# A gated layer moved into the wait for gathered rows: positional part in two turns, gated parts of batches 0 and 1 ahead of the last batch

## The chip, the core and the metric

The kernel runs on one core of a Trainium2 chip. The metric is device time in microseconds (us) of one execution. The core has TensorE (PE, matmuls and transposes), VectorE (DVE), ScalarE (ACT), GpSimd (POOL) and SyncE (SP, which here only starts plain DMAs). Engines run their own instruction lists and meet through semaphores.

## The reference, cut to what matters

An audio tower over 4 batches. Each batch has 750 inputs, hence T = 735 positions of width 64. Layers 0 to 3 follow one another, and each is a residual attention-like part and a residual feed-forward part:

```python
h = tok(x)                                 # 16-tap convolution
h = h + mamba(ln(h))                       # forward and backward scans
h = h + product_keys(ln(h))                # 8 heads, top 16 of 4096 keys: rows gathered from a table
h = h + state_space(ln(h)); h = h + moe_top2(...)
h = h + window_attention(ln(h)); h = h + moe_capacity(ln(h))   # capacity counted over all batches, in order
h = h + gated_attention(ln(h)); h = h + moe_top2(ln(h))
```

The gated attention is what the change moves:

```python
patch = softmax(q @ k.T * scale)                    # per batch and head
pos = softmax(rel @ Wpos.T + bpos)                  # of the distances alone, the same for every batch
attn = (1 - g) * patch + g * pos; attn = attn / attn.sum(-1)
out = attn @ v
```

## The kernel before, in words

Positions lie in NT = 6 tiles of 128 partitions. The whole program is one list of stages; each engine runs its share of a stage and then waits until all engines are through with it (`joined`), so stages follow one another strictly. Within a stage the engines work as a pipeline over units, such as a tile and a head.

For each batch there is a `front` (convolution, norm, Mamba), a `choose` (norm and `topk`, which writes the indices and weights of 16 rows for each position and head), and a `back` (product-key attention, state space, experts, window attention, experts, and `gated_value`, which keeps the hidden values in `hall` and the gated layer's v in `vall`). The positional part computes the second softmax times v for all four batches at once: its matmuls take 32 columns, 4 batches by 8. A gated part then does the rest of the last layer for one batch and stores it.

Beside this runs the fetch of table rows. GpSimd goes through 4 x 48 gathers in order (tile and head), each of 16 indirect DMAs of one row for each partition, into a ring of 3 buffers (`SLOTS`). It waits for the indices of a tile (`chosen`) and for a free buffer (`used`). ScalarE multiplies the landed rows with their weights (L322, 16 activations in 4 groups), VectorE adds them up in 4 steps (L348, the last in L351 into `kv`, which also frees the buffer). These scales and adds are written into the instruction lists of whatever stage is going on: `plan` runs through the stages' `length`s when the program is built, gives each gather a due time 20.5 us (`STEP`) after the one before, and `scales` and `adds`, called at many points of a stage, put in what is due. A stage that calls neither takes none. `kv` can take rows of the next batch once `pk_project` of the batch before has read it.

`swap(c, b)` ends the wait for batch b: it takes all scales and adds still missing, and VectorE then loads `hidden` of that batch (L1951). `back(c, b)` follows. The order before is:

```python
front 0, choose 0, front 1, choose 1, front 2,
swap 0, back 0, choose 2,
swap 1, back 1, front 3, choose 3 (tiles 0, 1),
swap 2, back 2 with choose 3 (tiles 2, 3) and choose 3 (tiles 4, 5) inside it,
swap 3, back 3, positional, gated 0, gated 1, gated 2, gated 3
```

The positional part's output `poso` lies in `kv` in the kernel before, and its spread weights `repeated` lie in two of the ring's buffers: both are free only when no gather is left.

Of the kernel before, what the change touches and what calls it, by code (L numbers as in the profile page):

```python
# [9 lines left out]
BF16 = mybir.dt.bfloat16  # L10
# [48 lines left out]
def weight_layout():  # L59

    w = {"ident": (P, P), "cos": (P, TP), "sin": (P, TP), "masks": (P, 2 * P), "blockones": (P, P),
         "ones": (P, P), "tri": (P, P), "iota": (P, 64), "headoff": (P, PH * TOPK), "valid": (P, NT),
         "bsel": (96, 32), "parts": (P, SPLIT), "rowlen": (P, TOPK), "rowstart": (P, TOPK)}
# [13 lines left out]
    return w  # L77


def setup_layout():  # L80

    return {"cv_r": (P, TAPS // 2 * D), "cv_i": (P, TAPS // 2 * D), "cv_ph": (P, TAPS // 2),
            "pk_q": (DK, 2 * PH * D), "pk_k": (DK, 2 * PH * NK)}
# [10 lines left out]
class Core:  # L94


    def __init__(self, nc):
# [10 lines left out]
        def sb(name, shape, dt=F32):  # L108
# [14 lines left out]
        self.sq = sb("squares", [P, NT, D])  # L123
# [10 lines left out]
        self.poso = self.kv[:, :, :, :].rearrange("p t s n -> p (t s n)")[:, 0:B * NT * D].rearrange(  # L134
            "p (b t d) -> p b t d", b=B, t=NT)
# [91 lines left out]
ARENA = 11664  # L227
# [152 lines left out]
def setup(c, weights, raw):  # L380
# [12 lines left out]
    with c.stage() as block:  # L393
# [18 lines left out]
        def _(dve):  # L412
# [10 lines left out]
            link(nc.vector.tensor_copy(c.masksb[:, :], c.W("masks")))  # L423
# [77 lines left out]
def norm(c, src, affine=None, stage="ln"):  # L501
# [5 lines left out]
    sq = c.sq[:, :, :]  # L507
# [1255 lines left out]
def positional(c, dist):  # L1763
# [4 lines left out]
    c.repeated = [c.fetch.rows[s][:, :, :].rearrange("p k n -> p (k n)")[:, 0:GH * GK].rearrange(  # L1768
        "p (h r) -> p h r", h=GH) for s in range(2)]
    t, t2, bias, a = c.take(DCOLS), c.take(DCOLS), c.take(GH), c.take(GH)  # L1770
    (loaded,) = c.sems("dist", loaded=16)
    with c.stage() as block:
        @block.sync
        def _(sp):
            sp.dma_start(t, dist).then_inc(loaded.sem, 16)

        @block.vector
        def _(dve):
            link = linker(c, dve)
# [12 lines left out]
    def finish(j, z, rz, o, link):
        link(nc.vector.tensor_tensor(a, rz, c.sg[:, :], ALU.mult))
        link(nc.vector.tensor_tensor(c.poss[:, j, :], a, z, ALU.mult))
        shape = [P, GH, B, GD]
        return nc.vector.tensor_tensor(c.poso[:, :, j, :].rearrange("p b (h d) -> p h b d", h=GH),
                                       o.rearrange("p (h b d) -> p h b d", h=GH, b=B),
                                       a.unsqueeze(2).unsqueeze(3).to_broadcast(shape), ALU.mult)
# [3 lines left out]
              finish=finish, pos=Distances(c, t, t2, bias))  # L1802


def gated_load(c, b, pcur, v):

    nc, stored = c.nc, c.stored
    with c.stage() as block:
        @block.vector
        def _(dve):  # L1810
            if stored:
                dve.wait_ge(*stored(32))
            nc.vector.tensor_copy(c.h[:, :, :].rearrange("p t d -> p (t d)").unsqueeze(1), c.hall[:, one(b), :])
            nc.vector.tensor_copy(pcur.rearrange("p t d -> p (t d)"),
                                  c.poso[:, one(b), :, :].rearrange("p b t d -> p (b t d)"))
# [4 lines left out]
def gated_project(c, q, k, v):  # L1820
# [5 lines left out]
    HB = TP // 2  # L1826
    r = [c.take(TP, GK) for _ in range(3)]
# [4 lines left out]
    made, first, rest, second, whole = c.sems("gp", made=n_u + 1, first=n_u, rest=n_u, second=2 * n_u, whole=n_u)  # L1832
# [13 lines left out]
    with c.stage() as block:  # L1846
        @block.tensor
        def _(pe):
# [13 lines left out]
        def _(act):  # L1862
# [16 lines left out]
            for u, (h, s) in enumerate(units):  # L1879
# [4 lines left out]
                if u:  # L1884
                    parts(u - 1)
            parts(len(units) - 1)

        @block.vector
        def _(dve):
# [17 lines left out]

            for u, (h, s) in enumerate(units):
# [72 lines left out]
def rest_of_next(c, aside, place):  # L1981

    if place in aside:
        choose(c, *aside[place])


def back(c, b, between=None):


    aside = between or {}  # L1990
# [19 lines left out]
    rest_of_next(c, aside, 0)  # L2010
# [6 lines left out]
    rest_of_next(c, aside, 1)  # L2017
# [15 lines left out]

def audio_tower(nc, x, weights, raw, dist, table, out):
# [11 lines left out]
    choose(c, 2, *every)  # L2046
    swap(c, 1)
    back(c, 1)
    front(c, x, 3)
    choose(c, 3, 0, 1)  # L2050
    swap(c, 2)
    back(c, 2, {0: (3, 2, 3), 1: (3, 4, 5)})
    swap(c, 3)
    back(c, 3)
    positional(c, dist)
    for b in range(B):
        c.free()

        halfway = B * NT * D
        q, k = (a[0:GK, at:at + GH * TP // 2].bitcast(BF16).rearrange("p (h n) -> p h n", h=GH) for a, at in (  # L2060
            (c.pv[:, :, :].rearrange("p t n -> p (t n)"), 0),
            (c.kv[:, :, :, :].rearrange("p t s n -> p (t s n)"), halfway)))
        v = c.take(NT * GH * 32).rearrange("p (t n) -> p t n", t=NT)
        o = c.take(NT * D).rearrange("p (t d) -> p t d", d=D)
        pcur = c.take(NT * D).rearrange("p (t d) -> p t d", d=D)
        part, wsum, rsum = c.take(GH), c.take(GH), c.take(GH)
        at = c.at
        gated_load(c, b, pcur, v)
        norm(c, c.h[:, :, :])
        gated_project(c, q, k, v)  # L2070

        def finish(j, z, rz, sums, link):

            shape = [P, GH, GD]
            oj = o[:, j, :].rearrange("p (h d) -> p h d", h=GH)
            link(nc.vector.tensor_tensor(part, rz, c.omg[:, :], ALU.mult))
            link(nc.vector.tensor_tensor(wsum, part, z, ALU.mult))
            link(nc.vector.tensor_tensor(wsum, wsum, c.poss[:, j, :], ALU.add))
            link(nc.vector.reciprocal(rsum, wsum))
            link(nc.vector.tensor_tensor(oj, sums.rearrange("p (h r) -> p h r", h=GH)[:, :, 0:GD], bc(part, shape, 2), ALU.mult))  # L2080
            link(nc.vector.tensor_tensor(o[:, j, :], o[:, j, :], pcur[:, j, :], ALU.add))
            return nc.vector.tensor_tensor(oj, oj, bc(rsum, shape, 2), ALU.mult)

        attention(c, GH, lambda j: (0, NT),
                  lambda h, j: q[:, h, j * P:(j + 1) * P],
                  lambda h, lo, hi: k[:, h, lo:hi],
                  lambda h, t: v[0:min(P, T - t * P), t, h * 32:(h + 1) * 32], 32, o, finish=finish)
        project(c, o, lambda m: c.W("ga_o"), 1, bias=c.W("ga_ob"))
        norm(c, c.h[:, :, :])
        experts(c, "m3", "top2_probs", ACT.Gelu, 1)  # L2090
        store(c, out, b)
# [29 lines left out]

def shape_constants():

    p = np.arange(P)
    big = np.float32(-1e30)
# [10 lines left out]
        "masks": np.concatenate([np.where(k < q, big, 0), np.where(k > q, big, 0)], axis=1),  # L2136
# [17 lines left out]
def lay_out(n):  # L2154
# [16 lines left out]
    for m, pre, names in (("m1", "L1_ffn_", ("Wr", "br", "W1", "b1", "W2", "b2")),  # L2171
# [24 lines left out]
           "pk_q": pq, "pk_k": pk}  # L2196
# [21 lines left out]
```

## Time and profile before

| | |
|---|---|
| median of 3 runs | 6097.59 us (6069.2 to 6100.03) |
| profiled execution | 6107.33 us, span of its instructions 6105.5 us |
| PE busy | 3322.6 us, 54% of the span |
| DVE busy | 3427.5 us, 56% |
| ACT busy | 2579.8 us, 42% |
| POOL busy | 3127.3 us, 51% |
| mean granted TensorE clock | 0.724 of full speed |

The span is the time from the first to the last instruction. A share is an average over stages that are limited by different things, so the table alone doesn't say what a change of order is worth; for that the joints between the stages have to be looked at.

### The profile page before, as it was taken

What the parts mean: (1) busy time and instruction counts of PE and PEld (TensorE: products, weight loads), DVE (VectorE), ACT (ScalarE), POOL (GpSimd) and SP (SyncE); (2) the same over time, 40 slices, a digit from 0 to 9 for tenths busy, and PEclk for the clock granted to TensorE, in tenths of its full rate; (3) what the DMA queues carried; (4) which work ended last, traced back from release to release, by engine and by line L of the source; (5) the groups of instructions that cost most, each with busy time, mean ns of one, the idle gap of its engine ahead of it and who ended that gap; (6) DMA issues with size and microseconds to landing.
All of it is one profiled execution on the core that took longest, in us unless ns stands there. A gap on an engine that the chain in (4) does not pass through costs nothing.

```text
span 6105.5 us, 57942 instructions
## 1 busy us (share of the span) xinstructions
PE 3322.6 (54%) x17016; PEld 2187.9 (36%) x17016; DVE 3427.5 (56%) x10316; ACT 2579.8 (42%) x6394; POOL 3127.3 (51%) x3076
## 2 busy tenths in 40 slices
PE   5405503509685003878650652581096977877868
PEld 3103202205544002545420332351055564645646
DVE  5896697714555942464565257742125467565565
ACT  2223423425464223556442443463232556454544
POOL 0177777777777777777777777767600000000000
PEclk9756655757797555878765675785577988988989
DMA  1011111112121112222111121111100000000000
GB/s 66 9 50 47 46 50 50 44 51 52 51 52 51 49 48 51 51 51 52 47 47 50 51 51 51 49 47 50 45 1 1 1 6 1 1 2 2 1 2 2
DMA packets 102650, 217.84 MB, mean 36 GB/s; under 512 B 52288, under 2 KB 52288, under 8 KB 102080
## 3 DMA queue, kind: packets, MB, share of 16 engines
q0 software_dynamic: 98304, 201.52, 13.0%
q1 hardware_dynamic: 4032, 12.62, 0.5%
q8 instruction: 137, 2.24, 0.2%
q14 instruction: 177, 1.45, 0.1%
HBM read 213.19 MB, written 0.75 MB: 35 GB/s over the span
## 4 chain that ended last, share of the span: by engine, by line
POOL 28%; PE 28%; DVE 24%; issue 11%; ACT 7%; ACTq 1%; DMA 1%; DVEq 0%; POOLq 0%; SPq 0%
POOL fetched L295 28%; PE psum L1069 6%; PE psum L1056 3%; PE psum L1040 3%; PE psum L1489 2%; PE psum L1498 2%; DVE fetched L348 2%; DVE arena L788 2%; DVE arena L797 2%; DVE arena L796 2%; PE psum L483 1%; PE psum L1373 1%; PE psum L1245 1%; DVE arena L792 1%; DVE arena L784 1%
## 5 line engine op out<-in xcount | busy, mean ns | idle before, releaser
L295 POOL DMA_INDIRECT fetched<-in_table_dram,rows x3072 | 3127.0, 1018 | 1280.6 <-issue 930.1
L322 ACT ACTIVATE fetched<-fetched,row_weights 128x128 f32<-128x128 f32 x3072 | 935.3, 390 | 975.6 <-DMA fetched<-in_table_dram,rows 945.4
L532 PE MATMUL psum<-weights,normed 128*64 128x128 f32 x276 | 67.1, 416 | 1425.4 <-DVEq L222 1082.4
L348 DVE TENSOR_TENSOR fetched<-fetched 128x1024 f32<-128x1024 f32 (+2 forms) x576 | 447.9, 778 | 623.0 <-ACT fetched L322 612.7
L1182 DVE TENSOR_REDUCE arena<-psum 128x1 f32<-128x735 f32 (+5 forms) x384 | 295.1, 769 | 538.8 <-PE psum L1044 352.8
L532 PEld LDWEIGHTS psum<-weights,normed 128*64 128x64 f32 x276 | 40.9, 164 | 1442.9 <-DVEq L222 1087.6
L1138 ACT ACTIVATE arena<-psum,arena 128x735 f32<-128x735 f32 (+5 forms) x384 | 287.7, 750 | 523.8 <-DVE arena L1182 523.7
L1056 PE MATMUL psum<-weights,arena 128*128 128x128 f32 x2112 | 345.5, 298 | 112.4 <-ACT arena L1109 76.9
L1056 PEld LDWEIGHTS psum<-weights,arena 128*128 128x128 f32 x2112 | 255.7, 155 | 174.0 <-ACT arena L1138 108.0
L1069 PE MATMUL psum<-arena 128*32 128x128 f32 (+1 forms) x2304 | 287.7, 276 | 0.0
L483 PE MATMUL psum<-conv_weight,arena 128*128 128x64 f32 x384 | 82.9, 421 | 332.6 <-DMA arena<-in_x_dram 332.6
L1320 ACT ACTIVATE arena<-psum,arena 128x256 f32<-128x256 f32 (+2 forms) x384 | 204.6, 539 | 125.9 <-DVE arena L1343 124.8
L626 PE MATMUL psum<-arena,bc_selector 96*128 96x368 bf16 x512 | 137.7, 406 | 211.1 <-DVE arena L734 194.4
L728 DVE TENSOR_TENSOR_SCAN arena<-arena 128x736 f32<-128x736 f32 x128 | 215.6, 1684 | 64.0 <-ACT arena L682 60.1
L634 PE MATMUL psum<-arena,weights 128*128 128x368 f32 x512 | 234.1, 591 | 29.7 <-DVE arena L734 29.7
L1040 PE MATMUL psum<-arena 64*128 64x512 f32 (+4 forms) x512 | 246.7, 589 | 4.1 <-ACTq L222 4.1
L1069 PEld LDWEIGHTS psum<-arena 128*32 128x32 f32 (+1 forms) x2304 | 236.5, 110 | 28.5 <-issue 1.1
L1069 PE MATMUL psum<-arena,product_values 128*64 128x128 f32 (+1 forms) x1344 | 234.1, 327 | 0.0
L1245 PE MATMUL psum<-arena 128*128 128x512 f32 (+2 forms) x384 | 206.8, 622 | 40.8 <-DVEq L222 40.8
L1111 DVE COPY arena<-psum 128x128 f32<-128x128 f32 (+4 forms) x640 | 170.7, 302 | 100.8 <-PE psum L1056 99.4
L1498 PE MATMUL psum<-normed_T,weights 128*128 128x384 f32 x512 | 215.0, 562 | 0.0
L1109 ACT ACTIVATE arena<-psum 128x512 f32<-128x512 f32 (+3 forms) x368 | 205.7, 559 | 12.3 <-PE psum L1056 12.1
(315 smaller groups left out, 7010.0 us busy)
## 6 DMA issues: line engine op xcount, KB each, us to landing
fetched<-in_table_dram,rows POOLq DMA_INDIRECT x3072
weights<-in_weights_dram SPq DMA_DIRECT2D x1, 7793.5 KB, 24.7
arena<-in_x_dram SPq DMA_DIRECT2D x4, 392.0 KB, 3.1
arena<-in_raw_dram SPq DMA_DIRECT2D x1, 1540.0 KB, 6.7
arena<-in_dist_dram SPq DMA_DIRECT2D x1, 687.5 KB, 4.1
out_dram<-hidden SPq DMA_DIRECT2D x4, 160.0 KB
out_dram<-hidden SPq DMA_DIRECT2D x4, 23.8 KB
```

Source lines behind the costliest of these rows:

```text
L295: pool.indirect_dma_start(self.rows[s][:, k, :], None, table, bass.IndirectOffsetOnAxis(ap=c.idx[:, b % RING, n:n + 1], axis=0)).then_inc( ...
L322: last = nc.scalar.activation(r[:, k, :], r[:, k, :], ACT.Copy, scale=c.wgt[:, b % RING, n:n + 1])
L348: self.link(nc.vector.tensor_tensor(r[:, 0:n, :], r[:, 0:n, :], r[:, n:2 * n, :], ALU.add))
L634: last = pe.matmul(c.ps[:, 6 + s, 0:H], c.W("ident"), hs[g % 2][:, s * H:(s + 1) * H], start=False, stop=(g == k * DS + DS - 1))
L728: nc.vector.tensor_tensor_scan(hs[g % 2], dA[g % 2], dBu[g % 2], 0.0, ALU.mult, ALU.add).then_inc(state.sem, 1)
L1040: last = pe.matmul(c.ps[:, sbank(u) + a // 512, 0:b - a], q(h, j), k(h, t0 * P + a, t0 * P + b), start=True, stop=True)
L1056: last = pe.transpose(c.ps[0:rows(t), 4 + n % 2, (t - a) * P:(t - a + 1) * P], probs[u % 2][:, (t - t0) * P:(t - t0) * P + rows(t)], c.W(" ...
L1069: last = pe.matmul(o, v(h, t), turned[n % 4][0:rows(t), (t - a) * P:(t - a + 1) * P], start=(t == t0), stop=(t == t1 - 1))
L1138: nc.scalar.activation(probs[u % 2][:, 0:w], sc[u % 2][:, 0:w] if pos else S(u, w), ACT.Exp, bias=nb[:, u:u + 1], scale=rowscale(h, j) if ...
L1182: nc.vector.tensor_reduce(nb[:, u:u + 1], src, AX.X, ALU.max, negate=True).then_inc(biased.sem, 1)
L1245: pe.matmul(S(u), q[:, j, hp, :], kk[:, :, t0:t0 + w], start=True, stop=True)
L1498: last = pe.matmul(c.ps[:, n % 2 * 2 + s, 0:HB], c.W(m + "_w1")[:, e * F + f * P:e * F + (f + 1) * P], c.yT[:, s * HB:(s + 1) * HB], start ...
```

## The change

It alters the order of the stages and what that needs. `front` 3 goes ahead of `swap` 1. `choose` 3 is done in one piece, between `back` 1 and `swap` 2. The positional part is done twice, each time for two batches' output: for batches 0 and 1 ahead of `swap` 2, for 2 and 3 after `back` 3. The gated parts of batches 0 and 1 go between `back` 2 and `swap` 3. To stand beside running gathers, `poso` gets memory of its own (two batches), the spread weights and the gated layer's `k` lie in the arena, the scratch of `norm` goes to PSUM and the window masks to the setup data, to make room. The moved stages get lengths, and `gated_project` gets calls of `scales` and `adds`. `swap` waits for the last store before it overwrites `hidden`.

```diff
@@ weight_layout, setup_layout
-    w = {... "masks": (P, 2 * P), ...}
+    setup: {... "masks": (P, 2 * P)}
@@ class Core
-        self.sq = sb("squares", [P, NT, D])
-        self.poso = self.kv[:, :, :, :].rearrange("p t s n -> p (t s n)")[:, 0:B * NT * D].rearrange(
-            "p (b t d) -> p b t d", b=B, t=NT)
+        self.poso = sb("positional_out", [P, 2, NT, D])
-ARENA = 11664
+ARENA = 11536
@@ setup
+            link(nc.vector.memset(c.vall[:, :, :, :, :].rearrange("p t h b d -> p (t h b d)"), 0.0))
@@ norm
-    sq = c.sq[:, :, :]
+    sq = c.ps[:, 2, 0:NT * D].rearrange("p (t d) -> p t d", d=D)
@@ positional
-def positional(c, dist):
+def positional(c, dist, pair):
-    c.repeated = [c.fetch.rows[s]... for s in range(2)]
-    with c.stage() as block:
+    with c.stage(6.0) as block:
-            for s in range(2):
-                w = c.W("ga_k" if s else "ga_q").rearrange("p (h d) -> p h d", d=GD)
-                for n in range(GK // GD):
-                    nc.vector.tensor_copy(c.repeated[s][:, :, n * GD:(n + 1) * GD], w)
@@ positional, finish: only the pair's columns of the four batches
+                                       o.rearrange("p (h b d) -> p h b d", h=GH, b=B)[:, :, 2 * pair:2 * pair + 2, :],
-              finish=finish, pos=Distances(c, t, t2, bias))
+              finish=finish, pos=Distances(c, t, t2, bias), length=180.0)
@@ gated_load
-    with c.stage() as block:
+    with c.stage(2.4) as block:
-            nc.vector.tensor_copy(pcur..., c.poso[:, one(b), :, :]...)
@@ gated_project
+    repeated = [c.take(GH * GK).rearrange("p (h r) -> p h r", h=GH) for _ in range(2)]
-    with c.stage() as block:
+    with c.stage(60.0) as block:
+                if u < 2:
+                    pe.wait_ge(*spread(u + 1))
+                c.fetch.scales(act, (u + 1) / n_u)
+            for s in range(2):
+                w = c.W("ga_k" if s else "ga_q").rearrange("p (h d) -> p h d", d=GD)
+                last = nc.vector.tensor_copy(repeated[s].rearrange("p h (n d) -> p h n d", d=GD), bc(w, [P, GH, GK // GD, GD], 2))
+                last.then_inc(spread.sem, 1)
+                c.fetch.adds(dve, (u + 1) / n_u)
@@ swap
+            if stored:
+                dve.wait_ge(*stored(32))
@@ back: rest_of_next and its two calls go
@@ def gated(c, b, out): the body of the old loop, with k in the arena, poso[:, b % 2], and lengths
+              ... finish=finish, length=150.0)
+    project(c, o, lambda m: c.W("ga_o"), 1, bias=c.W("ga_ob"), length=6.0)
+    experts(c, "m3", "top2_probs", ACT.Gelu, 1, length=33.0)
@@ audio_tower
     swap(c, 0)
     back(c, 0)
     choose(c, 2, *every)
+    front(c, x, 3)
     swap(c, 1)
     back(c, 1)
-    front(c, x, 3)
-    choose(c, 3, 0, 1)
+    choose(c, 3, *every)
+    positional(c, dist, 0)
     swap(c, 2)
-    back(c, 2, {0: (3, 2, 3), 1: (3, 4, 5)})
+    back(c, 2)
+    gated(c, 0, out)
+    gated(c, 1, out)
     swap(c, 3)
     back(c, 3)
-    positional(c, dist)
-    for b in range(B):
-        ... one gated part each
+    positional(c, dist, 1)
+    gated(c, 2, out)
+    gated(c, 3, out)
```

## Rows read from the trace of the kernel before

**Rows 1.** The page: busy times, chain that ended last, group of the gathers

```profile
PE 3322.6 (54%) x17016; PEld 2187.9 (36%) x17016; DVE 3427.5 (56%) x10316; ACT 2579.8 (42%) x6394; POOL 3127.3 (51%) x3076
...
POOL 28%; PE 28%; DVE 24%; issue 11%; ACT 7%; ACTq 1%; DMA 1%; DVEq 0%; POOLq 0%; SPq 0%
...
L295 POOL DMA_INDIRECT fetched<-in_table_dram,rows x3072 | 3127.0, 1018 | 1280.6 <-issue 930.1 <-DVE row_weights L909 279.9 <-DVE gathered L351 70.7
```

**Rows 2.** VectorE in order of time: start us, us, instruction, idle before

```profile
2368.06 0.36 DVE L1951 COPY hidden<-hidden_of_batches 128x384 f32<-128x384 f32 x1
...
3282.90 0.29 DVE L909 TENSOR_TENSOR row_weights<-arena 128x128 f32<-128x128 f32 x1
...
3397.22 0.36 DVE L1951 COPY hidden<-hidden_of_batches 128x384 f32<-128x384 f32 x1
...
4168.84 0.56 DVE L1736 COPY gated_v_of_batches<-psum 128x384 f32<-128x384 f32 x1 [2.52 <-PE psum L1728]
...
4417.24 0.36 DVE L1951 COPY hidden<-hidden_of_batches 128x384 f32<-128x384 f32 x1
```

**Rows 3.** Busy time by stretch: stretch, its length, engines, clock, DMA, GB/s

```profile
1941.00:2193.80 252.80, 18.27 (x30) 7.12 (x30) 239.69 (x1418) 66.25 (x198) 189.36 (x187) 0.52 0.19 49
2193.80:2368.10 174.30, 0.00 (x0) 0.00 (x0) 26.59 (x41) 46.52 (x156) 133.61 (x134) 0.50 0.20 50
2368.10:2948.00 579.90, 450.20 (x2346) 296.79 (x2346) 278.54 (x597) 315.80 (x904) 443.23 (x448) 0.79 0.20 51
2948.00:3185.70 237.70, 146.74 (x430) 81.06 (x430) 159.50 (x182) 98.84 (x219) 177.61 (x158) 0.69 0.18 46
3185.70:3283.20 97.50, 6.59 (x14) 2.93 (x14) 81.58 (x479) 33.35 (x91) 74.83 (x75) 0.54 0.20 50
...
3606.50:3698.00 91.50, 7.22 (x14) 3.12 (x14) 81.55 (x479) 28.80 (x75) 70.04 (x70) 0.54 0.20 51
3767.70:3863.70 96.00, 7.34 (x14) 3.12 (x14) 83.41 (x481) 28.80 (x75) 73.44 (x75) 0.54 0.20 51
...
4417.20:4944.30 527.10, 445.77 (x2346) 297.33 (x2346) 215.83 (x494) 192.11 (x471) 0.00 (x0) 0.81 0.00 1
4944.30:5093.40 149.10, 118.14 (x876) 97.30 (x876) 119.18 (x243) 115.18 (x199) 0.00 (x0) 0.90 0.02 6
5093.40:5346.60 253.20, 193.47 (x1218) 138.59 (x1218) 146.49 (x316) 127.57 (x225) 0.00 (x0) 0.88 0.01 2
```

**Rows 4.** The same view: three stages beside gathers and without

```profile
2368.10:2574.20 206.10, 176.47 (x822) 111.62 (x822) 73.48 (x146) 110.91 (x321) 157.53 (x159) 0.74 0.20 51
4417.20:4600.70 183.50, 173.10 (x822) 109.40 (x822) 52.43 (x111) 63.74 (x160) 0.00 (x0) 0.76 0.00 1
2645.30:2863.40 218.10, 181.50 (x1054) 115.23 (x1054) 125.31 (x247) 138.05 (x424) 166.60 (x170) 0.88 0.20 51
4664.20:4870.20 206.00, 180.87 (x1054) 117.41 (x1054) 101.06 (x205) 93.39 (x264) 0.00 (x0) 0.88 0.00 1
61.80:231.80 170.00, 104.19 (x334) 50.14 (x334) 130.17 (x136) 54.51 (x60) 0.00 (x0) 0.85 0.00 0
2973.10:3185.40 212.30, 126.03 (x334) 60.51 (x334) 155.84 (x176) 94.06 (x203) 158.45 (x138) 0.72 0.17 43
```

**Rows 5.** Gathers within front 3 (2948 to 3185): busy, mean ns, idle before

```profile
L295 POOL DMA_INDIRECT fetched<-in_table_dram,rows x158 | 177.9, 1126 | 60.1 <-issue 47.5 <-DVE gathered L351 12.6
```

**Rows 6.** Two stretches of the last back, columns as in rows 3

```profile
4440.00:4460.00 20.00, 20.00 (x66) 10.65 (x66) 4.21 (x13) 6.08 (x24) 0.00 (x0) 0.50 0.00 1
4520.00:4540.00 20.00, 20.00 (x117) 12.64 (x116) 8.07 (x13) 8.20 (x19) 0.00 (x0) 1.00 0.00 1
```

**Rows 7.** VectorE in order of time: squares, a PSUM source, the memset

```profile
5094.27 1.34 DVE L1816 MEMSET arena<- 128x1536 f32 x1 [0.27 <-issue]
...
5097.12 0.56 DVE L515 TENSOR_TENSOR squares<-normed 128x384 f32<-128x384 f32 x1
...
4600.72 0.55 DVE L1406 TENSOR_TENSOR hidden<-hidden,psum 128x384 f32<-128x384 f32 x1 [8.80 <-PEq L222]
```

More of the change, by code:

```diff
@@ L59, in weight_layout @@
 def weight_layout():
-    w = {"ident": (P, P), "cos": (P, TP), "sin": (P, TP), "masks": (P, 2 * P), "blockones": (P, P),
+    w = {"ident": (P, P), "cos": (P, TP), "sin": (P, TP), "blockones": (P, P),
          "ones": (P, P), "tri": (P, P), "iota": (P, 64), "headoff": (P, PH * TOPK), "valid": (P, NT),
@@ L82, in setup_layout @@
     return {"cv_r": (P, TAPS // 2 * D), "cv_i": (P, TAPS // 2 * D), "cv_ph": (P, TAPS // 2),
-            "pk_q": (DK, 2 * PH * D), "pk_k": (DK, 2 * PH * NK)}
+            "pk_q": (DK, 2 * PH * D), "pk_k": (DK, 2 * PH * NK), "masks": (P, 2 * P)}
 def columns(layout):
@@ L422, in _ @@
             nc.vector.tensor_copy(c.identb[:, :], c.W("ident")).then_inc(trig.sem, 1)
-            link(nc.vector.tensor_copy(c.masksb[:, :], c.W("masks")))
+            link(nc.vector.tensor_copy(c.masksb[:, :], R("masks")))
             link(nc.vector.tensor_copy(c.bselb[:, :], c.W("bsel")))
@@ L1831, in gated_project @@
     n_u = len(units)
-    made, first, rest, second, whole = c.sems("gp", made=n_u + 1, first=n_u, rest=n_u, second=2 * n_u, whole=n_u)
+    spread, made, first, rest, second, whole = c.sems("gp", spread=2, made=n_u + 1, first=n_u, rest=n_u, second=2 * n_u, whole=n_u)
     scale = (float(GD) ** -0.5, 1.0)
@@ L1940, in swap @@
 def swap(c, load):
-    nc = c.nc
+    nc, stored = c.nc, c.stored
     with c.stage(0.5) as block:
@@ L1978, in _, with back @@
             nc.vector.tensor_copy(c.hall[:, one(b), :], c.h[:, :, :].rearrange("p t d -> p (t d)").unsqueeze(1))
[L1981 to L1990, printed above, removed]
+def back(c, b):
     half = lambda h: slice(h % 2 * D, h % 2 * D + D)
@@ L2016, in back @@
     experts(c, "m1", "top2_logits", ACT.Gelu, 1, length=33.0)
-    rest_of_next(c, aside, 1)
     norm(c, c.h[:, :, :])
@@ L2031, in back, with gated, finish @@
     gated_value(c, b)
+def gated(c, b, out):
+    c.free()
+    q, k = (a.bitcast(BF16).rearrange("p (h n) -> p h n", h=GH) for a in (
+        c.pv[0:GK, :, :].rearrange("p t n -> p (t n)")[:, 0:GH * TP // 2], c.take(GH * TP // 2, GK)))
+    v = c.take(NT * GH * 32).rearrange("p (t n) -> p t n", t=NT)
+    o = c.take(NT * D).rearrange("p (t d) -> p t d", d=D)
+    part, wsum, rsum = c.take(GH), c.take(GH), c.take(GH)
+    gated_load(c, b, v)
+    norm(c, c.h[:, :, :])
+    gated_project(c, q, k, v)
+    def finish(j, z, rz, sums, link):
+        nc = c.nc
+        shape = [P, GH, GD]
+        oj = o[:, j, :].rearrange("p (h d) -> p h d", h=GH)
+        link(nc.vector.tensor_tensor(part, rz, c.omg[:, :], ALU.mult))
+        link(nc.vector.tensor_tensor(wsum, part, z, ALU.mult))
+        link(nc.vector.tensor_tensor(wsum, wsum, c.poss[:, j, :], ALU.add))
+        link(nc.vector.reciprocal(rsum, wsum))
+        link(nc.vector.tensor_tensor(oj, sums.rearrange("p (h r) -> p h r", h=GH)[:, :, 0:GD], bc(part, shape, 2), ALU.mult))
+        link(nc.vector.tensor_tensor(o[:, j, :], o[:, j, :], c.poso[:, b % 2, j, :], ALU.add))
+        return nc.vector.tensor_tensor(oj, oj, bc(rsum, shape, 2), ALU.mult)
+    attention(c, GH, lambda j: (0, NT),
+              lambda h, j: q[:, h, j * P:(j + 1) * P],
+              lambda h, lo, hi: k[:, h, lo:hi],
+              lambda h, t: v[0:min(P, T - t * P), t, h * 32:(h + 1) * 32], 32, o, finish=finish, length=150.0)
+    project(c, o, lambda m: c.W("ga_o"), 1, bias=c.W("ga_ob"), length=6.0)
+    norm(c, c.h[:, :, :])
+    experts(c, "m3", "top2_probs", ACT.Gelu, 1, length=33.0)
+    store(c, out, b)
 def audio_tower(nc, x, weights, raw, dist, table, out):
@@ L2046, in audio_tower @@
     choose(c, 2, *every)
+    front(c, x, 3)
     swap(c, 1)
     back(c, 1)
-    front(c, x, 3)
-    choose(c, 3, 0, 1)
+    choose(c, 3, *every)
+    positional(c, dist, 0)
     swap(c, 2)
-    back(c, 2, {0: (3, 2, 3), 1: (3, 4, 5)})
+    back(c, 2)
+    gated(c, 0, out)
+    gated(c, 1, out)
     swap(c, 3)
     back(c, 3)
-    positional(c, dist)
-    for b in range(B):
[L2057 to L2091, printed above, removed]
+    positional(c, dist, 1)
+    gated(c, 2, out)
+    gated(c, 3, out)
     c.fetch.plan()
@@ L2117, in _, with window_masks @@
             c.fetch.issue(pool, table)
+def window_masks():
+    q, k = np.arange(P)[:, None], np.arange(P)[None, :]
+    big = np.float32(-1e30)
+    return np.concatenate([np.where(k < q, big, 0), np.where(k > q, big, 0)], axis=1)
 def shape_constants():
     p = np.arange(P)
-    big = np.float32(-1e30)
     q, k = p[:, None], p[None, :]
@@ L2195, in lay_out @@
     raw = {"cv_r": taps(n["L0_tok_w_real"]), "cv_i": taps(n["L0_tok_w_imag"]), "cv_ph": np.repeat(ph.T, D, axis=0),
-           "pk_q": pq, "pk_k": pk}
+           "pk_q": pq, "pk_k": pk, "masks": window_masks()}
     x = np.asarray(n["x"])
```

14 lines of the change are left out of this document (3 added, 11 removed).

## Prediction

> **What bounds the kernel now.** I read the page first: its busy shares and its chain of work. No engine is busy for much more than half of the span, yet the chain that ended last runs through POOL for 28% of it, all on L295, the indirect gathers of table rows [rows 1]. A gather of one tile and head is 16 such instructions. Over 192 gathers their busy time, issue time and waits are 3127.0 + 930.1 + 70.7 us, so 21.5 us each; where nothing disturbs them they go at 134 instructions in 174.3 us [rows 3], 20.8 us for 16.
>
> Next I read VectorE in order of time at the joints, the copies of `swap` (L1951). Between the last work of the stage before and that copy the core waits for rows: 2193.8 to 2368.1, 3283.2 to 3397.2 and 4169.4 to 4417.2 [rows 2, 3]. The table of stretches shows what such a wait is, by the first of them: TensorE at 0, VectorE with a few adds, POOL going on [rows 3]. After 4417.2 it is the other way round: no gather is left, and 6105.5 - 4417.2 = 1688.3 us are last `back` (527), positional part (149.1) and four gated parts (253.2 each) [rows 3]. So the kernel has 536 us of waits in which engines have nothing to do, and 149.1 + 2 x 253.2 = 655.5 us of work for batches 0 and 1 that needs no row of batch 3 and is done after the last wait. The joint of batch 0 isn't touched by the edit.
>
> **The change, part by part.** The terms are of the profiled span.
>
> *Waits removed: -536.1.* 174.3 + 114.0 + 247.8. Whether they go is decided joint by joint, between new compute and gathers.
> - Batch 1: `choose` 2 ended at 2193.8 and the joint was left at 2368.1; now `front` 3 (237.7) comes between, and work ends at 2193.8 + 237.7 = 2431.5 [rows 3]. `front` slows gathers: in its stretch a DMA_INDIRECT takes a mean of 1126 ns and 12.6 us go to waiting for adds [rows 5], against 1018 over the run [rows 1]. For the 8 gathers that are left this is some 30 us, so rows are there by about 2400. No wait.
> - Batch 2: from 2431.5 `back` 1 (579.9), `choose` 3 (252.8) and the positional part (149.1 plus load, 189): 1022 us. Gathers need 48 x 20.8 = 998, less three already made in the ring (62), plus 41 until the first add frees a slot (`norm` and `pk_project` come first), plus 10 from last issue to swap: 987, and up to 20 more in the positional part. Slack is 15 to 35 us, and this is the tight joint.
> - Batch 3: `back` 2 without the `choose` parts (about 580) and two gated parts (2 x 253.2 plus load): 1150 us against the same 987. Slack is over 100 us, so compute sets this joint and the end.
> The planner that writes scales and adds into stages has to place them there too. Its stage lengths add up to 546.1 for a `back`, 266 for a gated part and 186 for the positional part: 1078 between the last two joints against 48 x 20.5 = 984 of gathers, so all adds of batch 3 get places before the joint.
>
> *`choose` 3 in one piece: -32.2.* Its three pieces took 97.5 + 91.5 + 96.0 = 285.0; `choose` 2, six tiles in one piece, took 252.8 [rows 3]. Two norms and two starts go.
>
> *A second positional part: +149.1.* The work is for all four batches' columns in either turn (the matmuls still read 32 columns), so the turn costs the whole 149.1 [rows 3]. Its 24 copies of weights lay behind the load of the distances; instead each gated part makes two broadcast copies while TensorE does the v product: 0, and 2 x 4 us if that cover failed.
>
> *Load of gathers on stages that had none: +103.* A gather brings 16 ACT scales and 4 VectorE adds. Its cost to a stage depends on how full those engines are [rows 4]. Same stage with and without: rotary and window 218.1 - 206.0 over 168/16 = 10.5 gathers, 1.2 us each; product-key part 206.1 - 183.5 over 10, 2.3 us; Mamba 212.3 - 170.0 over 9, 4.7 us. From the product-key pair, one gather is (110.9 - 63.7)/10 = 4.7 us of ACT and (73.5 - 52.4)/10 = 2.1 us of VectorE. The ends are thus 1.2 and, if nothing overlaps, 6.8. In the positional part ACT is busy 115.2 and VectorE 119.2 of 149.1 us [rows 3], so I take 4.7: 8.5 gathers, 40 us. In a gated part they are busy 127.6 and 146.5 of 253.2; I take 3.0, between the window's and Mamba's, as a unit goes from engine to engine: 21 gathers until the last add, 63 us.
>
> *Small terms: +5.* The new memset of `vall` in setup is like that of 1.34 us [rows 7]. `norm` now puts squares in PSUM, 46 times: same-size VectorE operations took 0.56 from SBUF and 0.55 with a PSUM source [rows 7], so 0, with +-3 kept. The copy of `pcur` goes, 4 x 0.3 us. The first adds after joints 1 and 2 may wait a few us, as the ring is full: +5 for it. The swapped places of `masks` leave the bytes loaded the same. SP's only moved transfers are `x` of batch 3, the distances (now twice, under 4 us exposed as before) and two stores, waited for where they were.
>
> Sum: 6105.5 - 536.1 - 32.2 + 149.1 + 103 + 5 = **5794 us** of span. The profiled execution took 6107.3 for its 6105.5 of span, and the median of the runs is 6097.6, 9.7 lower. With the same offsets I predict **5786 us**.
>
> **A rule weighed.** In the last `back`, TensorE is granted 0.50, the lower level of 1.2 GHz, from 4440 to 4460 though it is busy all the time, and 1.00, 2.4 GHz, from 4520 on; matmuls in 20 us are 66 and 117 [rows 6]. The Trainium skill, "TensorE: Matmul & The Clock Gate", section "What's actually happening", says that the default state is throttled and that sustained activity releases it; by that the idle at the joints would be what makes the starts slow, and without it they would be fast. This trace speaks against it here, as the low stretch lies inside full busy time. The reading has a result of its own and is rival B.
>
> On the gathers, "SBUF — State Buffer", section "SBUF: two separate sides", says that a VectorE operation with two SBUF inputs keeps GpSimd off a shared port for the instruction. The 1126 ns beside Mamba agree in sign [rows 5]. The positional part has such operations, which speaks against this change at its tight joint; that is rival A.
>
> **Rivals.**
> A. *Gathers set the joints of batches 2 and 3.* If the VectorE work of the moved stages slows gathers as Mamba does, batch 2 comes 20 to 50 us later against 15 to 35 of slack, and the load is nearer to its serial end. For: Mamba's row. Against: beside `back` they keep 20.8. With 25 us of wait and load at 5 us for each of 29.5 gathers (+45): 5855. At the serial end, 6.8: 5785 + 98 + 25 = 5908.
> B. *Warm starts.* If the idle at the joints caused the slow starts, some 75 us at half rate in each of three `back`s become 40: -105, 5680. Against: the same low stretch comes after TensorE had already risen.
> C. *Lower clock in the moved stages.* Scales and adds spread TensorE's work; at 0.50 a gated part's 193.5 us of matmuls at 0.88 become 340, +87, twice, and the positional part's 118.1 at 0.90 become 213, +64: 5786 + 238 = 6024. Against: the loaded and bare `back` show the same clock, 0.88 and 0.88, 0.74 and 0.76 [rows 4].
> D. *Slower: gathers stand while the moved stages run.* POOL may only go on when an add frees a slot of three. If the adds written into positional and gated stages fall badly, the ring stands there and the work hides nothing. Place: 189 + 2 x 285 = 759 us of stages. Price: all of it stands less two ring fills (125): the swap of batch 3 at 4417 + 634 = 5051, and 1182 behind it: 6233. It turns slower than before once that swap lies behind 6105.5 - 1182 = 4923, that is when the gathers lose over 506 of the 759 us. For: single waits for an add of 11 us exist [rows 5]. Against: VectorE is free 40% of a gated part.
> E. *Nothing gained:* the rows would have to be as late as before relative to the work. No row speaks for it.
>
> **How the numbers follow.** Forecast 0.72, A 0.12, B 0.05, C 0.06, D 0.03, E 0.02. The forecast's own range comes from the load: 1.2 for each of 29.5 gathers gives 5786 - 68 = 5718, 5.5 gives 5845. Taking in most of A at the high end and leaving B, C, D and E out, the range is 5715 to 5895. Within 0.5% is about what a measurement of this kernel can't tell from no change: faster 0.95, same 0.02, slower 0.03.
>
> **What would show it.** Right: the copies of `swap` near 2433, 3455 and 4610 with TensorE busy until a few us before each; POOL done near 4500, inside the second gated part; 1182 us from the last swap to the end; `choose` 3 one piece of 253; a loaded positional part of some 190 and gated parts of 285. Wrong: TensorE at 0 ahead of the swap of batch 2 (A), matmuls at 1.00 right after swaps (B), granted clock under 0.7 in gated parts (C), POOL rows with long waits for L351 in the positional and gated stretches (D).

## Result and the profile after

The changed kernel takes 5774.08 us, the median of 4 runs (5765.49 to 5777.54); the kernel before, in the same runs, 6096.6 (6069.2 to 6100.03). The ratio is 0.9472, with a 95% interval of 0.9452 to 0.9491: 5.3% faster. Run again later with five rounds it was 5767.29, a ratio of 0.9446 (0.9433 to 0.9459). The forecast was 5786, within 5715 to 5895.

The page of the changed kernel, its busy times, its chain and the group of the gathers, answers to [rows 1]:

```profile
PE 3466.8 (60%) x17880; PEld 2292.1 (40%) x17880; DVE 3535.6 (61%) x10499; ACT 2671.1 (46%) x6578; POOL 3155.7 (55%) x3076
...
PE 13%; DVE 3%; ACT 2%; issue 1%; DMA 0%; ACTq 0%; DVEq 0%; SPq 0%
...
L293 POOL DMA_INDIRECT fetched<-in_table_dram,rows x3072 | 3155.5, 1027 | 1317.5 <-issue 931.1
```

Every engine is busy for longer, with one positional part more, in a shorter span. POOL issues the same 3072 gathers; their mean went from 1018 to 1027 ns. The chain as printed covers only 19% of the span, so it can't be set against the 28% of POOL in [rows 1]; the joints have to show it. Here VectorE is shown in order of time at the three joints, each the last add of a batch (L349) and the copy of `swap` (now L1952):

```profile
2421.25 0.29 DVE L349 TENSOR_TENSOR gathered<-fetched 128x128 f32<-128x128 f32 x1
...
2448.43 0.36 DVE L1952 COPY hidden<-hidden_of_batches 128x384 f32<-128x384 f32 x1 [0.19 <-ACTq L220]
...
3469.99 0.29 DVE L349 TENSOR_TENSOR gathered<-fetched 128x128 f32<-128x128 f32 x1
...
3476.18 0.36 DVE L1952 COPY hidden<-hidden_of_batches 128x384 f32<-128x384 f32 x1 [0.20 <-ACTq L220]
...
4504.47 0.29 DVE L349 TENSOR_TENSOR gathered<-fetched 128x128 f32<-128x128 f32 x1
...
4602.31 0.36 DVE L1952 COPY hidden<-hidden_of_batches 128x384 f32<-128x384 f32 x1 [2.63 <-DMA out_dram<-hidden]
```

The rows are there 27, 6 and 98 us before the joint. The three waits of 174.3, 114.0 and 247.8 us [rows 2, 3] are gone, and what ends the last idle time is only the store of batch 1, 2.63 us. The table of stretches has its columns as in [rows 3]: stretch, its length, then busy us and number of instructions of PE, PEld (TensorE's weight loads), DVE, ACT and POOL, then granted clock, DMA share and GB/s. Its lines are `front` 3, `back` 1, `choose` 3, the first positional part, `back` 2, gated parts 0 and 1, the last `back`, the second positional part, gated part 2.

```profile
2197.00:2448.40 251.40, 152.07 (x430) 82.83 (x430) 157.38 (x179) 103.31 (x232) 177.95 (x157) 0.66 0.16 43
2448.40:3029.20 580.80, 459.85 (x2346) 305.55 (x2346) 281.79 (x601) 312.71 (x896) 429.37 (x434) 0.78 0.19 50
3029.20:3285.10 255.90, 18.80 (x30) 7.18 (x30) 238.27 (x1416) 67.53 (x202) 191.31 (x192) 0.51 0.19 49
3285.10:3476.20 191.10, 124.77 (x876) 101.51 (x876) 140.04 (x259) 155.39 (x342) 142.43 (x133) 0.87 0.19 50
3476.20:4052.20 576.00, 452.38 (x2346) 299.46 (x2346) 279.00 (x597) 315.90 (x904) 434.05 (x436) 0.79 0.19 50
4052.30:4330.60 278.30, 203.37 (x1218) 142.51 (x1218) 179.41 (x368) 184.18 (x432) 212.19 (x210) 0.84 0.19 51
4330.60:4602.30 271.70, 198.46 (x1218) 140.29 (x1218) 169.19 (x352) 163.34 (x353) 109.57 (x105) 0.85 0.10 27
4602.30:5115.60 513.30, 431.10 (x2346) 288.85 (x2346) 215.68 (x493) 193.59 (x472) 0.00 (x0) 0.83 0.00 1
5115.60:5263.90 148.30, 118.06 (x876) 96.98 (x876) 116.22 (x218) 115.61 (x199) 0.00 (x0) 0.90 0.02 6
5263.90:5517.00 253.10, 193.54 (x1218) 138.91 (x1218) 147.26 (x316) 127.61 (x225) 0.00 (x0) 0.88 0.01 2
```

The gain is the 536 us of waits and 29 of `choose` 3, less a second positional part and less what the moved stages are lengthened by gathers: 191.1 beside 148.3, and 278.3 and 271.7 beside 253.1. What the edit alters beside the order shows no cost in the stages that kept their place: joint 0 is where it was within the spread of executions, and a gated part without gathers takes 253.1 us, before 253.2.

### The profile page after: what moved, and what is told of

It is laid out like the page before. It is cut to its first block and busy times, and to the rows that moved or that the text cites. A ratio compares the mean times of both kernels' runs of the same rounds, so it can differ in the third digit from the quotient of the medians.

```text
span 5770.3 us, 60315 instructions
## 1 busy us (share of the span) xinstructions
PE 3466.8 (60%) x17880; PEld 2292.1 (40%) x17880; DVE 3535.6 (61%) x10499; ACT 2671.1 (46%) x6578; POOL 3155.7 (55%) x3076
## 5 line engine op out<-in xcount | busy, mean ns | idle before, releaser
L293 POOL DMA_INDIRECT fetched<-in_table_dram,rows x3072 | 3155.5, 1027 | 1317.5 <-issue 931.1
L320 ACT ACTIVATE fetched<-fetched,row_weights 128x128 f32<-128x128 f32 x3072 | 940.2, 390 | 541.7 <-DMA fetched<-in_table_dram,rows 518.7
L1055 PE MATMUL psum<-weights,arena 128*128 128x128 f32 x2400 | 391.6, 298 | 342.3 <-ACT arena L1137 206.2
L1055 PEld LDWEIGHTS psum<-weights,arena 128*128 128x128 f32 x2400 | 291.7, 156 | 418.0 <-issue 239.7
L482 PEld LDWEIGHTS psum<-conv_weight,arena 128*128 128x128 f32 x384 | 82.2, 333 | 503.0 <-issue 503.0
L1110 DVE COPY arena<-psum 128x128 f32<-128x128 f32 (+3 forms) x736 | 193.8, 300 | 116.1 <-PE psum L1055 113.7
L1068 PEld LDWEIGHTS psum<-arena 128*32 128x32 f32 (+1 forms) x2304 | 238.2, 111 | 30.2 <-issue 1.6
L1108 ACT ACTIVATE arena<-psum 128x512 f32<-128x512 f32 (+3 forms) x416 | 233.5, 561 | 9.2 <-PE psum L1055 9.0
L831 PE MATMUL psum<-folded_keys,normed_T 128*128 128x512 f32 x96 | 68.0, 871 | 280.3 <-ACT arena L845 269.6
```

The source lines that it names most:

```text
L293: pool.indirect_dma_start(self.rows[s][:, k, :], None, table, bass.IndirectOffsetOnAxis(ap=c.idx[:, b % RING, n:n + 1], axis=0)).then_inc( ...
L320: last = nc.scalar.activation(r[:, k, :], r[:, k, :], ACT.Copy, scale=c.wgt[:, b % RING, n:n + 1])
L1055: last = pe.transpose(c.ps[0:rows(t), 4 + n % 2, (t - a) * P:(t - a + 1) * P], probs[u % 2][:, (t - t0) * P:(t - t0) * P + rows(t)], c.W(" ...
L1068: last = pe.matmul(o, v(h, t), turned[n % 4][0:rows(t), (t - a) * P:(t - a + 1) * P], start=(t == t0), stop=(t == t1 - 1))
L1108: ins = nc.scalar.activation(dst, src, ACT.Copy)
```

## Experiments

Each kernel is the changed kernel with the edit shown. Four move stages back, one takes the scales and adds out of the gated stages, four look for a better plan. Each kernel was profiled in one execution, the changed kernel in two.

### Front 3 back behind back 1

```diff
-    front(c, x, 3)
     swap(c, 1)
     back(c, 1)
+    front(c, x, 3)
     choose(c, 3, *every)
```

> Only front 3 goes back behind back 1, all else as in the changed kernel. Theory (compute sets the joints once work stands in the waits): the wait at the joint of batch 1 comes back, its swap at about 2371 as rows allow, then back 1 (581), front 3 (240), choose 3 (256) and the positional part (some 175 to 190) reach the joint of batch 2 at about 3630 with no wait, and the span is 3630 + 576 + 545 + 1168 = about 5920, 150 slower than the changed kernel. Rival (the gathers set the pace of the whole, so it doesn't matter where front 3 stands): within 20 us of the changed kernel's 5770.

Measured: 5924.39 us, a ratio to the kernel before of 0.9698 (0.9643 to 0.9753), span 5911.0. VectorE in order of time, again last add and `swap` copy for batches 1 and 2, and the copy for batch 3:

```profile
2365.03 0.29 DVE L349 TENSOR_TENSOR gathered<-fetched 128x128 f32<-128x128 f32 x1
2365.36 0.36 DVE L1952 COPY hidden<-hidden_of_batches 128x384 f32<-128x384 f32 x1
...
3425.62 0.27 DVE L349 TENSOR_TENSOR gathered<-fetched 128x128 f32<-128x128 f32 x1
...
3602.26 0.36 DVE L1952 COPY hidden<-hidden_of_batches 128x384 f32<-128x384 f32 x1 [0.20 <-ACTq L220]
...
4739.49 0.36 DVE L1952 COPY hidden<-hidden_of_batches 128x384 f32<-128x384 f32 x1 [2.62 <-DMA out_dram<-hidden]
```

Joint 1 follows its last add by 0.3 us, so it waits for rows; joint 2 comes 177 us behind its rows. The gathers aren't what sets the pace of the whole: they would have allowed joint 2 at 3426, and the core arrives at 3602. The span is 141 us longer, as the theory had it within 10, though it had joint 2 at 3630: the positional part took 158 us and not 175 to 190, as the rows of batch 2 had all been added up at 3426, ahead of it.

### Both gated parts, or one, back behind back 3

```diff
     back(c, 2)
-    gated(c, 0, out)
-    gated(c, 1, out)
     swap(c, 3)
     back(c, 3)
+    gated(c, 0, out)
+    gated(c, 1, out)
```

> Both gated parts of batches 0 and 1 go behind back 3; front 3, choose 3 and the first positional turn stay as in the changed kernel. Theory: compute reaches the joint of batch 3 at 4052 and waits for rows until about 4490; behind it stand 513 + 2 x 253 + 148 + 506, so the span is about 6160, slower than the kernel before by some 55 in spite of front 3 and choose 3. Rival (front 3 ahead of joint 1 and choose 3 in one piece bring a good part of the gain by themselves): 5950 to 6000.

The second kernel moves gated 1 alone:

> Only the gated part of batch 1 goes behind back 3. Theory: the joint of batch 3 is now set by the last gather, swap at about 4490 instead of 4331, and the span is 4490 + 1168 + 253 = about 5910, so +140: less than the 253 of the part, since the first 160 us of the wait it filled were needed anyway. Rival (gated parts beside gathers cost nearly what they save): under 5830.

Measured: with both late 6145.86 us, ratio 1.0057 (1.0038 to 1.0077), span 6138.5; with one late 5898.22, ratio 0.9655 (0.9602 to 0.9709), span 5885.2. The stretch ahead of the last joint in the first of them, and two 20 us stretches of its last `back`, which the account of rival B below uses; then the stretch ahead of the last joint in the second:

```profile
4045.00:4463.00 418.00, 0.00 (x0) 0.00 (x0) 57.90 (x88) 100.23 (x336) 314.00 (x313) 0.50 0.19 49
4503.20:4523.20 20.00, 20.00 (x63) 10.46 (x62) 5.29 (x12) 4.33 (x15) 0.00 (x0) 0.50 0.00 0
4543.20:4563.20 20.00, 20.00 (x114) 11.98 (x115) 8.38 (x14) 8.21 (x21) 0.00 (x0) 1.00 0.00 1
...
4321.00:4467.60 146.60, 0.00 (x0) 0.00 (x0) 22.43 (x35) 36.71 (x124) 105.36 (x106) 0.50 0.18 48
```

With the gated parts gone from there, TensorE is at 0 for 418 us. All that was done at joints 1 and 2 only brings the core sooner to a wait for rows whose end the gathers set: the core is there at 4045, before at 4169, but rows are there at 4463, before at 4417. The kernel is no faster than the one before, and its span is 33 us longer. Both spans are some 20 us under the theory's, which had the rows at 4490. So the gated parts ahead of the last joint carry the whole gain: 368 us for two, of which 253 for the first (6138.5 to 5885.2) and 115 for the second (5885.2 to 5770.3), since with the first alone the core is at the joint at 4321, and rows allow it at 4468: 147 us of wait are left to fill, and the part takes 272 there.

### The first positional part behind back 2

```diff
     choose(c, 3, *every)
-    positional(c, dist, 0)
     swap(c, 2)
     back(c, 2)
+    positional(c, dist, 0)
```

> The first positional turn goes from ahead of the joint of batch 2 to behind back 2. Theory: it stood in a wait that is there without it. The joint of batch 2 is then set by gathers at about 3455 (3476 now), the turn costs its full 150 to 190 behind back 2, and the span is about 5920. Rival A of the forecast (the joint of batch 2 was set by gathers slowed by the turn itself): the swap of batch 2 would come at 3400 or earlier, and the span would be 5870 or less.

Measured: 5940.06 us, ratio 0.9724 (0.9691 to 0.9757), span 5940.5. The wait at joint 2, the positional part, gated part 0, and a piece of the last `back`, whose swap is at 4756.4 (the piece is for rival B below):

```profile
3281.00:3443.00 162.00, 0.00 (x0) 0.00 (x0) 28.16 (x49) 42.90 (x144) 124.52 (x124) 0.50 0.19 50
4022.90:4219.90 197.00, 129.43 (x876) 104.35 (x876) 139.99 (x256) 157.52 (x343) 154.72 (x139) 0.85 0.19 51
4220.00:4504.20 284.20, 199.89 (x1218) 141.13 (x1218) 176.80 (x366) 180.74 (x417) 180.09 (x178) 0.85 0.16 43
...
4836.40:4856.40 20.00, 20.00 (x61) 10.71 (x60) 4.95 (x8) 5.14 (x13) 0.00 (x0) 0.50 0.01 2
```

The wait of 162 us is there without the part, and the joint comes at 3443 in place of 3476. So the part costs 33 us where it stands in the changed kernel and 197 elsewhere. The span is 20 us above the theory's 5920; the part cost 7 more than its upper bound, and the last `back` was 16 longer than in the changed kernel (529.2 against 513.3). The part also delays the rows: the last add of batch 2 is at 3442.8 here and at 3470.0 beside the part. Of these 27 us, 18 are the gathers' own (the last of them ends at 3434.0 here, at 3452.3 there); the other 9 are the place that the plan gives the last adds inside the part, where `swap` alone takes them as soon as they can be made. The gathers of the changed kernel within the part (3285.1 to 3476.2), with columns as in [rows 5]:

```profile
L293 POOL DMA_INDIRECT fetched<-in_table_dram,rows x133 | 143.3, 1077 | 48.7 <-issue 40.2 <-DVE gathered L349 8.5
```

An instruction takes 1077 ns on average, against 1010 in the wait of the kernel with the part late, which makes 9 us over 133, and 8.5 us go to waiting for adds; together that is the 18 us. Rival A's mechanism is real at that size, and short of what would make the joint wait for it. The Trainium skill, "SBUF — State Buffer", section "SBUF: two separate sides", says that a VectorE operation with two SBUF inputs and a GpSimd operation that reads SBUF lock each other out of a shared port for a whole instruction. The longer mean agrees in sign, and no run here separates the port from other causes.

### No adds in the gated stages

```diff
-    with c.stage(60.0) as block:                                # gated_project
+    with c.stage(0.0) as block:
-              ... finish=finish, length=150.0)
-    project(c, o, lambda m: c.W("ga_o"), 1, bias=c.W("ga_ob"), length=6.0)
+              ... finish=finish, length=0.0)
+    project(c, o, lambda m: c.W("ga_o"), 1, bias=c.W("ga_ob"), length=0.0)
-    experts(c, "m3", "top2_probs", ACT.Gelu, 1, length=33.0)
+    experts(c, "m3", "top2_probs", ACT.Gelu, 1, length=0.0)
```

> The changed kernel with lengths 0 for the gated stages, so that the planner puts next to no scales and adds into them (as if they were the kernel before's). This is rival D made real for the two gated parts. Theory: about 20 gathers of batch 3 are left at 4052; three fill the ring, one or two more get through at the norms, so 15 follow after the gated parts, 4052 + 506 + 320 = 4880 for the swap of batch 3 and a span of about 6050; the whole gain of the two parts is lost but for their load. Rival (the place of the adds matters little, as swap takes what is missing): under 5850.

Measured: 6103.43 us, ratio 1.0000 (0.9989 to 1.0012), span 6086.8. Gated parts 0 and 1 and the wait behind them:

```profile
4039.20:4294.70 255.50, 191.90 (x1218) 138.24 (x1218) 149.99 (x320) 130.91 (x240) 27.08 (x25) 0.88 0.03 8
4294.70:4550.00 255.30, 191.80 (x1218) 138.19 (x1218) 150.18 (x321) 132.76 (x243) 16.92 (x16) 0.88 0.02 6
4550.00:4917.20 367.20, 0.00 (x0) 0.00 (x0) 52.45 (x80) 90.13 (x303) 272.68 (x272) 0.50 0.19 49
```

POOL issues 25 and 16 instructions where it issued 210 and 105, and the 17 gathers (272/16) left over are waited for at the joint. The theory had 15 gathers left and a span of 6050; the span is 37 above it. The same order of stages without the lengths gives no gain at all: moving work into a wait needs the scales and adds in it. The parts themselves are 23 and 16 us shorter, which is a direct measure of the load.

### Another STEP, and other lengths

The changed kernel's `front` 3 is 14 us longer than it was. ScalarE's scales there (L320 after, L322 before), in the changed kernel:

```profile
L320 ACT ACTIVATE fetched<-fetched,row_weights 128x128 f32<-128x128 f32 x172 | 52.1, 387 | 62.7 <-DMA fetched<-in_table_dram,rows 50.9 <-DVEq L220 11.7
```

and in the kernel before:

```profile
L322 ACT ACTIVATE fetched<-fetched,row_weights 128x128 f32<-128x128 f32 x160 | 48.6, 387 | 44.4 <-DMA fetched<-in_table_dram,rows 40.8 <-DVEq L222 3.6
```

So the first try was a slower plan, with the changed kernel run again beside it:

```diff
-STEP = 20.5
+STEP = 21.5
```

> STEP from 20.5 to 21.5 us, so that scales and adds are planned at about the pace that gathers keep. ScalarE waits 50.9 us for landing rows within front 3 in the changed kernel. Theory: a good part of these are scales written ahead of their rows, and each holds up Mamba's decays: front 3 falls from 251 towards 240, and the span by 5 to 15 us. Rival: later adds hold the ring, the gathers of batch 2 end later than now (3470), and the joint of batch 2 waits: same or up to 30 slower.

Measured: 5897.43 us, ratio 0.9648 (0.9629 to 0.9666).

> The changed kernel itself beside the next two: 5774 within its spread.

Measured: 5767.29 us, ratio 0.9446 (0.9433 to 0.9459), so the slower plan loses 130 us. Theory and rival had both missed it, though `front` 3 did fall as the theory said, to 243.3. With this plan two joints wait for rows again: `front` 3 ends at 2468.4 and the copy of `swap` is at 2488.4, and at joint 2 VectorE shows, from the last instruction of the positional part on:

```profile
3526.27 0.29 DVE L1788 TENSOR_TENSOR positional_out<-psum,arena 128x128 f32<-128x128 f32 x1
...
3559.89 0.29 DVE L349 TENSOR_TENSOR gathered<-fetched 128x128 f32<-128x128 f32 x1
3560.22 0.36 DVE L1952 COPY hidden<-hidden_of_batches 128x384 f32<-128x384 f32 x1
```

Then a faster plan, `STEP = 20.0`:

> STEP from 20.5 to 20.0. With 21.5 the ring's waits for adds rose from 103 to 283 us and all joints came later (1385, 2488, 3560, 4711), as stages take 6% longer than their planned lengths and the gathers are held to the stretched plan: 21.5 x 1.065 = 22.9 us each, where the free pace is 20.8. Theory: at 20.0 the plan asks for 21.3, so the joint of batch 0, the one that gathers still set, comes some 10 to 15 us earlier (1345 to 1350), the rest follows, and the time is 5755 to 5765. Rival: scales written earlier wait for their rows inside Mamba and attention and give back more than that: 5775 to 5800.

Measured: 5841.44 us, ratio 0.9577 (0.9552 to 0.9602), by the ratios some 70 us slower than the changed kernel: outside both ranges again. Then the lengths:

```diff
-STEP = 20.5
+STEP = 20.9
-    with c.stage(190.0) as block:      # mamba
+    with c.stage(206.0) as block:
-    with c.stage(38.0 * n_t) as block: # topk
+    with c.stage(41.0 * n_t) as block:
 # product-key attention 160 to 170, rotary 53 to 57, window 128 to 138, positional 180 to 186, gated attention 150 to 162
```

> The planner's lengths fitted to what stages take beside gathers (Mamba 190 to 206, topk 38 to 41 a tile, product-key attention 160 to 170, rotary 53 to 57, window 128 to 138, positional 180 to 186, gated attention 150 to 162) and STEP 20.9, the pace gathers keep. Theory: scales wait less for rows within Mamba (50.9 us in front 3 now) and the ring waits less: 5750 to 5765. Rival: the drift of the plan against the clock was harmless, or was what kept adds early enough: 5775 or more.

Measured: 5809.33 us, ratio 0.9522 (0.9504 to 0.9539): the rival's side. And these lengths with `STEP = 20.5`:

> The fitted lengths with the changed kernel's STEP of 20.5. In the run with 20.9 the joints of batches 0 and 1 came 10 us earlier than in the changed kernel and only what lay behind them was later. Theory by what the two STEP runs showed (20.0 too early for the rows, 21.5 too late for the ring): with lengths that no longer stretch the plan, 20.5 is really under the gathers' 20.8 to 20.9, so scales stand in front of their rows more than in the changed kernel, and the time is 5790 to 5840. Rival: the fit alone is worth the 10 us at the joints, and the time is 5755 to 5770.

Measured: 5843.95 us, ratio 0.9575 (0.9555 to 0.9595), 4 us over the theory's bound. The next table adds up what each plan waits for: ScalarE at L320 for landing rows, POOL at L293 for a buffer's add. The first number is of the whole run. The second is of the stretch from the copy of `swap` for batch 0 to that for batch 3, as ahead of joint 0 the gathers set the pace and ScalarE's waits need not cost anything.

| plan | median us | ScalarE for rows | POOL for adds | swap copies of batches 0 to 3 |
|---|---|---|---|---|
| changed kernel | 5774.08 | 518.7, 113.2 | 103.3, 80.9 | 1363, 2448, 3476, 4602 |
| the same, run again | 5767.29 | 540.7, 139.7 | 112.6, 89.0 | 1360, 2448, 3474, 4601 |
| STEP 21.5 | 5897.43 | 477.8, 112.9 | 282.8, 239.1 | 1386, 2488, 3560, 4711 |
| STEP 20.0 | 5841.44 | 593.2, 142.6 | 136.2, 121.2 | 1361, 2477, 3515, 4669 |
| lengths, 20.9 | 5809.33 | 638.8, 124.9 | 101.5, 94.4 | 1352, 2438, 3480, 4618 |
| lengths, 20.5 | 5843.95 | 730.0, 243.6 | 150.1, 140.6 | 1343, 2471, 3520, 4677 |

The late plan, STEP 21.5, holds POOL: 239 us against 81 and 89, and joints 1 and 2, which the rows set again, come 40 and 84 us later. The earliest plan, the last row, holds ScalarE: 244 us against 113 and 140. Its joint 0, which gathers set, comes 20 us earlier, and everything behind it 23 to 75 later. For the two plans between them the waits don't explain the loss. With STEP 20.0 ScalarE waits 143 us, next to the 140 of the changed kernel's own repeat, and POOL 32 to 40 more; yet `back` 0 alone, with no joint in it, takes 599.5 us against 580.6, and its rotary and window stage 232.6 against 218.8, though ScalarE's waits for rows in all of that `back` were 13.9 us against 21.4. What makes it longer stays open. No plan tried beats that of the changed kernel.

## Why the prediction was right

The forecast's case held, and its steps compare as follows (span, forecast and measured).

- *Waits removed, -536.1.* All three went. Joints were forecast near 2433, 3455 and 4610, and came at 2448, 3476 and 4602. That joint 2 would be the tight one held, with 6 us left of the 15 to 35 forecast. The path of compute was right (1028 us from copy to copy, forecast 1022), that of the rows too short: 1022 us to the last add, forecast 987 to 1007. It took most of the slack, so that this joint has no wait is in part luck.
- *`choose` 3, -32.2.* 255.9 in place of 285.0: -29.1.
- *Second positional part, +149.1.* 148.3.
- *Load on the first positional part, +40.* 191.1 - 148.3 = 42.8, over 133/16 = 8.3 gathers. That a stage with both ScalarE and VectorE well filled pays near ScalarE's whole 4.7 us for a gather was right: 5.1.
- *Load on the gated parts, +63.* 278.3 + 271.7 - 2 x 253.1 = 43.8. The number of gathers was right (336 scales, 21 gathers), the price too high: 2.1 us each, not 3.0. That is near the product-key stage's 2.3, and not the middle between window and Mamba. The kernel without adds in the gated stages gives the same: 39 us less load with 302 scales, 19 gathers, fewer.
- *Small terms, +5.* They were put at the first adds behind joints 1 and 2, and nothing of them is seen there: `back` 1 takes 580.8, before 579.9, and `back` 2 is shorter. Joint 0 comes 5.8 us later (1363.5 against 1357.7). This is within the spread of executions: in the changed kernel, its repeat and the five kernels that differ from it only behind this joint the copy is at 1355.4 to 1363.5.
- *`front` 3, not in the sum.* 251.4 against 237.7, +13.7. In the repeat it is 251.2. I moved it at its old length, which is the step that was overlooked. ScalarE waits 50.9 us for rows in it where it waited 40.8, and POOL 26 for an add where it waited 12.6. Put back behind `back` 1, with the same plan, it takes 239.9. But the place alone doesn't make it longer: ahead of joint 1 with the fitted lengths and STEP 20.9 it takes 238.2, with ScalarE's waits and POOL's back near the old ones (the stretch, then ScalarE's scales and POOL's gathers in it):

```profile
2199.50:2437.70 238.20, 139.11 (x430) 76.34 (x430) 154.89 (x173) 102.74 (x228) 173.85 (x156) 0.71 0.18 45
...
L320 ACT ACTIVATE fetched<-fetched,row_weights 128x128 f32<-128x128 f32 x168 | 51.1, 387 | 52.2 <-DMA fetched<-in_table_dram,rows 45.0 <-DVEq L220 7.2
...
L293 POOL DMA_INDIRECT fetched<-in_table_dram,rows x156 | 173.9, 1114 | 59.3 <-issue 47.1 <-DVE gathered L349 12.2
```

  So the 13.7 us go with where the plan puts scales and adds in it, and a better plan for this one stage is a worse one for the whole (5809).
- *`back` 2, not in the sum.* 576.0; before, 772.2 from swap to end less 187.5 for the two `choose` pieces, 584.7. -8.7.
- *The last `back`, not in the sum.* 513.3 against 527.1, -13.8, in the repeat some 9. It goes with TensorE's granted clock, in the last section.

Load -16.4 against forecast, choose +3.1, front +13.7, the two `back`s -22.5, start and second part 0: -22 of the 24 us by which the span (5770.3) came under 5794. The number was near in part by luck, as `front` 3 and the last `back` cancelled; neither was forecast.

*Rival A* has its mechanism shown (rows 27 us later at joint 2 beside the positional part, 18 of them by the gathers) but not its outcome. *Rival B*, that idle at the joints makes slow starts, fell. `back` 1 takes 580.8 us with no wait ahead of it and took 579.9 with one of 174. The last `back` of the kernel with both gated parts late starts after 418 us without any matmul and is granted 1.00 from 4543 to 4563, 80 to 100 us behind its swap; the kernel with the positional part late has no such wait and is still at 0.50 from 4836 to 4856, as far behind its swap. *Rival C* fell: the loaded gated parts had 0.84 and 0.85, the bare ones 0.88, and the positional part 0.87 and 0.90. *Rival D* is what the kernel without adds in the gated stages does, for two of its three stages, and it was right in kind: 6087 of span against 5770. *Rival E*, that nothing is gained, fell with the joints: all three waits are gone.

## What to carry to other kernels

Work moved into a wait is worth the wait it fills, and no more: the second gated part brought 115 us of its 253. Moving earlier what lies between two waits is worth nothing as long as a later joint still waits for the slow stream; set up the times of arrival of both sides at every joint and look for the last one that waits. A background stream that other engines serve must be served from the moved stages too, or the order brings nothing (ratio 1.0000 here); and the plan of that service is a tuned number of its own, here sharp to half a microsecond in 20.

## What the runs showed that I had not expected

- The planner's STEP: from 20.5 to 20.0 the kernel loses some 70 us, to 21.5 some 125 to 130, and lengths nearer to the measured ones lose 35 to 70. With waits at the joints such errors may have had somewhere to go. That is argued, not shown: the plans weren't tried on the kernel before.
- The low stretch of TensorE's clock at the start of the last `back` has two lengths for the same stage. In all twelve profiles the granted clock is 1.00 for some 10 us, from 10 to 14 us behind the swap on, and then falls to 0.50 though TensorE is busy all the time. It is at 1.00 again 70 to 72 us behind the swap in eight of them, and 99 to 101 us behind it in four: the kernel before, STEP 21.5, the positional part late, and the fitted lengths with 20.9. Two stretches of the changed kernel, from 24 and 72 us behind its swap on, and the second of them in the kernel before:

```profile
4626.30:4670.30 44.00, 44.00 (x137) 23.15 (x137) 10.22 (x26) 11.97 (x43) 0.00 (x0) 0.50 0.00 0
4674.30:4700.30 26.00, 26.00 (x148) 15.33 (x148) 10.95 (x20) 10.27 (x27) 0.00 (x0) 1.00 0.00 1
...
4489.20:4515.20 26.00, 26.00 (x79) 14.11 (x78) 6.12 (x11) 6.73 (x18) 0.00 (x0) 0.50 0.00 1
```

  The last `back` takes 513 to 518 us in the eight and 527 to 529 in the four. No gather is left in it in any kernel, and it doesn't go with the wait ahead of it: 418 us in one of the eight, no wait for rows in three of the four. What decides it is open.
